# Loads by token tiles, scale loads behind the first spreads, and another order at a pair's end

### What is the reference?

```python
# x, ctx: (8, 512, 256) f32
def retention(Q, K, V):                    # 16 heads of 16
    q, k, v = xpos(split(Q)), xpos(split(K), downscale=True), split(V)
    scores = einsum('bhsd,bhtd->bhst', q, k) * D[None]   # D: causal decay mask
    return einsum('bhst,bhtd->bhsd', scores, v)          # back to (8, 512, 256)

x = x + tanh(g_xattn) * retention(_layernorm(x), ctx, ctx)
h = _layernorm(x)
for blk in range(3):                       # six quantised 256 x 256 layers with LoRA, rank 32
    y = _qlora_linear(h, layer 2*blk)      # (q / 7.5 - 1) * scale of 16 inputs, + bias, + lora
    y = gelu(_layernorm(y) * gamma + beta)
    h = _qlora_linear(y, layer 2*blk + 1) + h
return x + tanh(g_ffn) * h
```

### What was edited?

The first sequence's x and ctx come in two halves by token tiles, in turn with the tables. The queries of slot 0 are spread before the scales are loaded, the scales come in eight loads of 16 partitions each instead of two, and the weights are asked for by ACT after unit 4 instead of by SP at the start. The three bf16 parts of the bias are made on three partitions and put into their rows by nine DMAs; before, they were made on 65 partitions and copied by ACT. LoRA evacuations, dequantisation, the w1 additions and the split of w2 move between units. DVE writes the output of slot 1 after the first scores and around the first state of the next pair, and PE computes the scores of unit 1 before that. The diff, cut to its core:

```diff
-            load_x(0, 0)
-            load_tables(0, 0)
-            load_ctx(0, 0)
-            load_tables(0, 1)
-            for side in range(2):
-                load_tables(1, side)
+            def load_first(dst, src, half, done):
+                tiles = slice(T // 2 * half, T // 2 * (half + 1))
+                sp.dma_start(dst[:, 0, tiles], src[0][:, tiles]).then_inc(done, 16)
+
+            for half in range(2):
+                load_first(x, x_v, half, x_in[0] if half else x_first)
+                load_tables(half, 0)
+                load_first(ctx, ctx_v, half, ctx_in[0] if half else ctx_first)
+                load_tables(half, 1)
             load_x(0, 1)
             load_ctx(0, 1)
-            sp.dma_start(q_int[:, :, :], q_d).then_inc(q_in, 16)
             sp.wait_ge(two_zero, 1)
-            spread_half(0, 0, 0)
-
+            spread_queries(0, 0)
             groups = P // GROUP
-            for k in range(NF):
-                sp.dma_start(w_scale[:, k, :],
-                             scale_d[k * groups:(k + 1) * groups].unsqueeze(1).broadcast_to([groups, GROUP, LAYERS * D])
-                             ).then_inc(scale_in[k], 16)
-            spread_half(0, 0, 1)
-            spread_queries(0, 1)
+            for g in range(groups):
+                sp.dma_start(w_scale[g * GROUP:(g + 1) * GROUP],
+                             scale_d.rearrange("(k g) o -> g k o", k=NF)[g].unsqueeze(0).broadcast_to(
+                                 [GROUP, NF, LAYERS * D])).then_inc(scale_in, 16)
+            spread_half(0, 1, 0)
+            sp.wait_ge(rows_zero, 1)
+            sp.wait_ge(bias_rounded, BIAS_PARTS)
+            for j in range(BIAS_PARTS):
+                for b in range(BLOCKS):
+                    sp.dma_start(bias_rows[PAIR_W * j:PAIR_W * j + 1, b], bias_parts[b:b + 1, j]).then_inc(bias_set, 16)
+            spread_half(0, 1, 1)
...
                 if p == 0:
-                    scale_w2(BLOCKS - 1)
-                    for b in range(BLOCKS - 1):
-                        w2_less_high(b)
+                    for b in range(1, BLOCKS):
+                        scale_w2(b)
                 elif more:
                     prepare_k(p + 1, 0, 0)
                 inverse_std(p, ln_event(0, 1, 0))
+                if p == 0:
+                    w2_less_high(0)
                 if more:
                     prepare_k(p + 1, 0, 0 if p == 0 else 1)
                 inverse_std(p, ln_event(0, 1, 1))
+                if p == 0:
+                    w2_less_high(1)
...
             pool.memset(q_two[:, :, :, :, :].rearrange("p s f j n -> p (s f j n)"), 0.0).then_inc(two_zero, 1)
+            for j in range(BIAS_PARTS - 1):
+                bias_less_row(j)
             pool.wait_ge(half_set, 1)
             pool.wait_ge(eps_set, 1)
             pool.wait_ge(gate_tanh, 1)
-            for s in range(SLOTS):
-                gate_rows(0, s)
-            for k in range(NF):
-                pool.wait_ge(scale_in[k], 16)
+            gate_rows(0, 0)
+            gate_rows(0, 1)
+            pool.wait_ge(scale_in, 16 * (P // GROUP))
             for b in range(BLOCKS):
                 scale_weight(2 * b, w1_scaled)
-            for b in range(BLOCKS - 1):
-                bias_less_row(b)
-                scale_w2(b)
+            scale_w2(0)
...
             def bias_part(j):
 
-                act.activation(bias_h[:, :, :], bias_f, ACT.Copy).then_inc(bias_rounded, 1)
-                act.wait_ge(bias_rounded, j + 1)
-                act.activation(bias_rows[32 * j:32 * j + 1], bias_h[32 * j:32 * j + 1], ACT.Copy).then_inc(bias_set, 1)
-
-            def evacuate_lora(turn):
-
-                for l in range(LORA_ROWS * turn, LORA_ROWS * (turn + 1)):
+                if j:
+                    act.wait_ge(bias_rest, j)
+                act.activation(bias_parts[:, j], bias_f, ACT.Copy, scale=-1.0).then_inc(bias_rounded, 1)
+
+            def evacuate_lora(layers):
+
+                for l in layers:
...
             def prepare_beside_first(u):
 
-                if u in (2, 4):
-                    act.wait_ge(bias_rest, u // 2)
-                    bias_part(u // 2)
-                if u in (3, 5):
-                    centre_w1((u - 3) // 2)
-                if u in (4, 5, 6):
-                    split_w2(u - 4)
-
-            act.wait_ge(const_in, 16)
-            act.activation(v_pair[:, :, :, :, :, :].rearrange("p s k h a e -> p (s k h a) e"),
-                           const[:, 0:HD].unsqueeze(1).broadcast_to([P, SLOTS * CHUNKS * HEADS, HD]),
+                if 1 <= u < 1 + BLOCKS:
+                    dequantise(2 * u - 1)
+                if u in (4, 6):
+                    centre_w1(u // 2 - 2)
+                if u in (5, 6):
+                    split_w2(u - 5)
+
+            act.wait_ge(eps_set, 1)
+            act.activation(v_pair[:, 0].rearrange("p k h a e -> p (k h a) e"),
+                           eps[:, 0:1].unsqueeze(1).broadcast_to([P, CHUNKS * HEADS, HD]),
                            ACT.Copy, scale=0.0).then_inc(v_zero, 1)
-            act.wait_ge(bias_centred, BLOCKS)
-            act.wait_ge(bias_set, 1)
+            act.dma_start(la[0:LORA_ROWS * RANK], la_d).then_inc(lora_in, 16)
+            act.dma_start(lbt[0:LORA_ROWS * RANK], lbt_d).then_inc(lora_in, 16)
+            act.wait_ge(bias_mean, 2)
+            act.activation(bias_f, bias_f, ACT.Identity, bias=bias_mv[0:BLOCKS, 0:1], scale=-1.0).then_inc(bias_centred, 1)
+            act.wait_ge(bias_centred, 1)
             bias_part(0)
             act.wait_ge(gate_in, 16)
             act.activation(tanh_gate[:, :], gate[:, :], ACT.Tanh).then_inc(gate_tanh, 1)
+            for j in range(1, BIAS_PARTS):
+                bias_part(j)
             act.activation(table[:, :], gate[:, :], ACT.Gelu)
+            act.wait_ge(const_in, 16)
             for u in range(UNITS):
                 evacuate_qk(0, u, bank[6 + u % 2])
+                if u == T:
+                    act.dma_start(q_int[:, :, :], q_d).then_inc(q_in, 16)
                 if u == 1:
                     act.wait_ge(v_zero, 1)
-                    spread_values(0, 0)
-                if u in (2, T + 1):
-                    evacuate_lora(u // T)
-                if u in (T, UNITS - 2):
-                    act.wait_ge(q_in, 16)
-                    for l in (0, 2, 4) if u == T else (1, 3, 5):
-                        dequantise(l)
+                    act.wait_ge(ctx_first, 16)
+                if u in (1, 2):
+                    spread_values(0, 0, range(u - 1, u))
+                if u == 3:
+                    evacuate_lora(range(2))
+                if u == 4:
+                    evacuate_lora(range(2, LAYERS))
+            act.wait_ge(q_in, 16)
+            for l in (0, 2, 4):
+                dequantise(l)
+            act.wait_ge(v_two_zero, 1)
             act.wait_ge(vec_in, 16)
...
                 for u in range(UNITS):
                     s, t = u // T, u % T
                     if u == 0:
+                        if p >= 1:
+                            output(p - 1, 1, range(0, 1))
                         evacuate_state(p, 0, 0)
+                        if p >= 1:
+                            output(p - 1, 1, range(1, 2))
                     if u + 1 < UNITS:
                         evacuate_scores(p, u + 1, 0)
                     if t < T - 1:
@@ -724,8 +753,11 @@
                         evacuate_state(p, (u + 1) // T, NC * ((u + 1) % T))
                     if u >= 1:
                         x1_statistics(p, u - 1)
-                    if p == 0 and 1 <= u < UNITS - 1:
-                        add_lora((u - 1) // NF, (u - 1) % NF)
+                    if p == 0 and u == 3:
+                        for k in range(NF):
+                            add_lora(0, k)
+                    if p == 0 and u in (4, 5):
+                        add_lora(1, u - 4)
...
+                        if p == 0 and e == 0:
+                            for k in range(NF):
+                                add_lora(BLOCKS - 1, k)
...
-                output(p, 1)
-
-            def centre_bias():
+                if not more:
+                    output(p, 1)
...
-                    pe.wait_ge(t_ev, 3 * UNITS * (p + 1))
+                    pe.wait_ge(t_ev, 3 * UNITS * (p + 1) if p else 3 * (UNITS - 1))
                     if p >= 1:
-                        pe.wait_ge(o_ev, 2 * SLOTS * p)
+                        pe.wait_ge(o_ev, 2 * SLOTS * p - 1)
...
             def pair(p, more):
-                if p == 0:
-                    scores(p, 0)
                 for u in range(UNITS):
                     s, t = u // T, u % T
                     update_state(p, s, NC * t)
-                    if u + 1 < UNITS:
+                    if u + 1 < UNITS and (u >= 1 or p == 0):
                         scores(p, u + 1)
                     out_from_state(p, u, 0)
+                    if u == 0:
+                        out_from_scores(p, u)
```

(88 more changed lines are left out.)

### Where does the old version spend its time?

One profiled execution on the slowest core, in us unless ns is written; L12 is line 12 of the kernel. 1 busy time (PEld: TensorE's weight loads), 2 busy tenths in 40 slices (PEclk: granted clock), 3 DMA queues, 4 the chain that ended last, 5 costly groups with the idle time before them and its releaser, 6 DMA issues.

```text
span 370.6 us, 9353 instructions
## 1 busy us (share of the span) xinstructions
PE 336.6 (91%) x3784; PEld 273.3 (74%) x3784; DVE 247.9 (67%) x665; ACT 225.3 (61%) x456; POOL 191.3 (52%) x292
## 2 busy tenths in 40 slices
PE   0776889999999899999999899999999999999994
PEld 0565777778778788778877688778877788878772
DVE  5695497656575786756666676756666786565664
ACT  3896257767768623667868423667868524664560
POOL 4220958897869014787778013787778012412210
PEclk9999899999999999999999999999999999999999
DMA  7976003300000503300101403300101400000003
GB/s 232 381 204 155 20 2 117 115 0 23 21 16 15 157 4 118 113 2 19 38 2 28 145 5 115 115 0 14 41 5 29 144 4 4 0 3 0 0 2 113
DMA packets 20073, 23.36 MB, mean 63 GB/s; under 512 B 1853, under 2 KB 18365, under 8 KB 19902
## 3 DMA queue, kind: packets, MB, share of 16 engines
q1 hardware_dynamic: 19296, 22.03, 19.6%
q10 hardware_dynamic: 734, 0.74, 0.8%
HBM read 14.37 MB, written 4.19 MB: 50 GB/s over the span
## 4 chain that ended last, share of the span: by engine, by line
PE 67%; DVE 13%; DMA 6%; ACT 6%; POOL 3%; issue 2%; SPq 1%; DVEq 0%; ACTq 0%; POOLq 0%
PE bank L992 9%; PE bank L848 9%; PE bank L953 8%; PE bank L961 8%; PE bank L906 5%; PE bank L998 5%; PE bank L887 5%; PE bank L869 4%; PE bank L979 4%; DMA q_two<-qT 3%; DVE st L633 3%; DMA tab<-in_tables 3%; PE bank L916 3%; PE bank L952 2%; DVE u_lo L690 2%
## 5 line engine op out<-in xcount | busy, mean ns | idle before, releaser
L296 POOL TENSOR_TENSOR ve<-mv,eps 128x2 f32<-128x2 f32 x64 | 12.8, 200 | 113.0 <-DVE mv L639 112.6
L633 DVE BATCH_NORM_STATS2 st<-bank 128x6 f32<-128x256 f32 x96 | 36.4, 421 | 42.1 <-PE bank L961 42.1
L408 ACT ACTIVATE zn<-bank,rs 128x256 f32<-128x256 f32 x96 | 40.6, 478 | 31.8 <-POOL rs L298 31.5
L953 PE MATMUL bank<-w,h 128*128 128x256 f32 x192 | 56.5, 380 | 0.0
L961 PE MATMUL bank<-w,h 128*128 128x256 f32 x192 | 54.5, 379 | 0.0
L662 DVE TENSOR_TENSOR sT<-bank,const 128x512 f32<-128x512 f32 x64 | 43.2, 685 | 14.3 <-PE bank L848 14.0
L417 ACT ACTIVATE u_exact<-bank 128x256 f32<-128x256 f32 x32 | 12.3, 384 | 60.3 <-PE bank L906 60.3
L298 POOL TENSOR_TENSOR rs<-ve,minus_half 128x2 f32<-128x2 f32 x64 | 45.0, 704 | 5.0
L439 ACT ACTIVATE u_hi<-bank,vec 128x512 fp32r<-128x512 f32 x48 | 35.0, 789 | 13.2 <-PE bank L979 13.2
L992 PE MATMUL bank<-u_hi,w_hi 128*128 128x512 f32 x96 | 41.8, 435 | 0.5 <-ACT u_hi L439 0.5
L697 DVE SCALAR_TENSOR_TENSOR h<-bank,vec,h 128x512 f32<-128x512 f32 x48 | 33.7, 745 | 11.1 <-PE bank L998 10.8
(11 more groups left out here) (87 smaller groups left out, 676.3 us busy)
## 6 DMA issues: line engine op xcount, KB each, us to landing
x<-in_x SPq DMA_DIRECT2D x8, 512.0 KB, 3.6
ctx<-in_ctx SPq DMA_DIRECT2D x8, 512.0 KB, 4.8
q_two<-qT SPq DMA_DIRECT2D x64, 64.0 KB, 2.0
out<-zn SPq DMA_DIRECT2D x8, 512.0 KB, 3.8
tab<-in_tables SPq DMA_DIRECT2D x4, 512.0 KB, 10.5
q_int<-in_qweights SPq DMA_DIRECT2D x1, 1536.0 KB, 15.0
shared<-in_scales SPq DMA_DIRECT2D x2, 768.0 KB
zn<-in_bias ACTq DMA_DIRECT2D x1, 195.0 KB
```

Of the source, the lines that this page charges most:

```text
L408: act.activation(zn[:, s, 2 * d + i, :], bank[2 * s + d][:, i * D:(i + 1) * D], ACT.Identity, scale=rs[:, s, d, i:i + 1]).then_inc(zn_read ...
L633: dve.bn_stats(st[:, s, d, i, :], src(s, d, i)).then_inc(ln_st, 1)
L953: pe.matmul(out, hT[s][:, 0, t * P:(t + 1) * P], w1[:, blk, 0, :], start=False, stop=False, skip_group_check=True)
```

### How long did it take before?

| | |
|---|---|
| time, median of 3 runs | 376.19 us (370.51 to 377.23) |
| profiled execution | 372.48 us, span 370.6 us |
| busy | PE 336.6 us (91%), DVE 247.9 (67%), ACT 225.3 (61%), POOL 191.3 (52%) |
| chain that ended last | PE 67%, DVE 13%, DMA 6%, ACT 6%, POOL 3% |
| granted clock of TensorE | 0.994 |

### Faster or slower?

Run time went up by 2.6%.

| | before | changed |
|---|---|---|
| time, median of 4 runs | 376.34 us (370.51 to 377.23) | 383.11 us (380.58 to 385.98) |
| ratio | | 1.0263 (95%: 1.0197 to 1.033) |
| profiled span | 370.6 us | 378.7 us |
| mean granted clock | 0.994 | 0.974 |

The interval of the ratio lies wholly above 1, so the kernel is slower, but it doesn't settle whether by more than 2%.

The account below looks back on a forecast made before the run. The prediction took loads to bound the first pair's start and PE the rest. It summed 7 us net at the start and 3.5 us at pair ends to 10.5 us off 376.2: 365 us, range 357 to 372.

Parts of the forecast that it names:

- the forecast gain: Whole kernel: 7 us net at the start and 3.5 us at pair ends, 10.5 us off 376.2.
- a risk for the first linear layer: First linear layer: late w1 holds it, part of the strongest case against, a hold of 12 us, kernel then about 378 us.
- the scores of unit 2: Start: slot 0's spreads go ahead of the scales, so these scores begin near 28 us, about 9 us earlier.
- The term of 2 us: Start: scales, nine bias rows and late weights press on slot 1's spreads and the w1 additions; 2 us given back.
- its way to the other side: Scale loads and bias rows hold slot 1's spreads, late w1 the first linear layer, for 12 us; kernel about 378 us.
- the 7 us of the forecast: Start: unit 2's scores about 9 us earlier, 2 us given back for crowding, 7 us net.
- The tables: Ahead of the first k product: 1.5 MB instead of 2 MB queued, 2 us less of the 10.22 us wait.
- The pair's end: Pair ends: PE's scores run during DVE's output, so about 1.2 us go, three times: 3.5 us.

### Why was the prediction wrong?

The forecast was 365 us, faster by 11; the kernel became slower, 383.11 us against 376.34 (ratio 1.0263). Two causes make the difference, one that ate the forecast gain and one that made most of the loss. The forecast was 10.5 us less; the profiled span grew by 8.1 us (370.6 to 378.7). Of these 18.6 us, 8.9 lie in the start (forecast 7 us shorter, measured 1.9 us longer) and 9.7 behind it.

**The loss: weight preparation moved onto the path of the first pair's layers.** The prediction had no term for this: it put the layers at nothing, as PE bounds the rest, and saw late weights only as a risk for the first linear layer. The change has ACT round block 2's second weight behind a gelu instead of in the attention. POOL, which works in order, waits 4.5 us for it, and the next pair's rotations and a normalisation that PE needs stand behind. ACT waits 5.8 us for that normalisation and PE 3.2 us for ACT, to 104.8 us, and the clock is at half from 102.9 to 109.7 us. With that rounding alone put back into the attention the ratio to the kernel before was 1.0138 (1.0057 to 1.0219) instead of 1.0263 (1.0197 to 1.033). The same edit on top of scales in two loads, timed together, took the kernel from 380.0 to 374.44 us. In both pairs of traces the first pair's layers took 66.1 us instead of 72.5 (64.9 before). This is the main cause of the slowdown. Two smaller parts of the same kind, 1.75 us of w1 additions on DVE behind the first residual and POOL's subtractions between two normalisations, cost 1.6 us by the traces: with both moved back, and a centring on ACT one step earlier, the layers took 64.5 us. The parts of that edit were not told apart.

**The lost gain: the wait was moved, not removed.** The prediction let the scores of unit 2 (third of the eight units of 128 tokens) begin 9 us earlier and gave back 2 us for crowded DMA engines. They began 5.2 us earlier, at 33.1 instead of 38.3 us: they no longer waited for their spread queries (queries copied by DMA into the layout that the scores read), but for PE's own work ahead of them, which begins with rotations of DVE that end at 25.9 us. The term of 2 us was mis-sized: 7.1 us were given back, as the start ended 1.9 us later than before instead of 7 us earlier. 1.5 MB of scales come at only about 130 to 150 GB/s, whether on half of the DMA engines or all.

The queries of slot 1, the pair's second sequence, are spread behind the scales. With the scales in two loads that spread took 16 us from issue to landing, and the wait for slot 0's queries had become one for slot 1's. In the changed kernel, with eight loads, it took about 12.5 us, but PE had by then stopped for 6.3 us of another cause (below), which hid most of that wait. The prediction named this hold of slot 1's spreads, with late weights for the first linear layer, as its way to the other side; the first half of it came, and it stood in the sum at 2 us.

And the idle time came dearer: before, PE idled 2.5 us and then had half clock for 3.4 us; changed, it idled 6.3 us and had half clock for 10.2 us. With the loads in two and the rounding put back the ratio to the kernel before was 1.0111 (374.44 us); with half of the scales left out as well it was 0.9719 (364.31 us), with no such wait and at full clock. There the start ended 8.2 us earlier than before, and 9.1 us earlier than with all scales: the 7 us of the forecast could be had, and the scales held them back. The weights (1.5 MB, from 22.8 to about 31 us) land in the same stretch; their part was not tested apart.

**Eight loads instead of two: a stop of its own, over the same stretch.** With scales in eight loads of 16 partitions PE stopped in mid-group (6.3 us, and 4.4 us in a second kernel with such loads); with two loads it did not, but waited 5.3 us for the spread. So this form cost little by itself: with it put back the ratio was 1.0222 (380.0 us) instead of 1.0263, the two intervals overlapping.

The number of engines is shown by the DMA share, 0.97 to 1.13 against 0.48 to 0.57. The Trainium skill, "DMA: Bandwidth & Descriptors", section "Why a DMA increments its semaphore by 16 and not by 1", states that a DMA runs on the largest number of engines up to 16 that divides the outermost sizes; 8 groups or 16 rows outermost agree with these shares.

That PE lacked its own instructions in that stop is the likeliest reading. The profile names no semaphore for it; both kernels stopped after the same 218 matmuls, 1.5 us apart; and the first packet of the instruction queue q8 began at 37.9 and 37.3 us, inside the stops, and at 29.3 and 29.9 us with two loads, where PE did not stop. That the scales on all 16 engines held this packet up fits these four traces, but no run isolates it. The Trainium skill, "Runtime: NRT & Kernel Launch", section "Instruction fetch mechanics", states that sequencers refill by DMA in blocks of 16 KiB; the profile's instruction queue q8 agrees, with 30 packets and 0.49 MB.

**The tables.** With less queued ahead of it the forecast was 2 us less wait ahead of the first k product; it came 1.0 us earlier (11.59 instead of 12.60 us).

**The pair's end.** At the end of each of the first three pairs PE waited for DVE's output; the forecast was that 1.2 us of scores beside it would go, three times, 3.5 us. The mechanism was right, the output left the chain, but ACT's spreading of the next values then ended last. The traces give 2.5 us for three ends; the kernel before with this alone took 372.31 us, ratio 0.9964 (0.9912 to 1.0017), so the runs don't settle the size.

**Still open:** how long half clock lasts after an idle stretch. It was 3.0 us with 1.5 us idle, 3.4 us with 2.5 us idle, 6.8 to 13.7 us with 4.1 to 6.3 us idle, and differed by 3.4 us between two kernels with nearly the same start. Slot 1's spreads ahead of the scales were not tried. Each trace is one execution, and of the changed kernel it is the fastest of four (380.58 us; the slowest took 385.98 us at a granted clock of 0.956), so how far half clock reaches in the others is not known.

### What carries over to other kernels?

When a load is moved behind a transfer on the chain, ask what the next transfer behind it is, and whether its own rate has changed: a slow load in order on a queue is only passed on to the next consumer. Before work is moved "off the attention" into a later stage, look there for in-order engines: one 0.7 us rounding late on ACT cost 6.4 us of the first layers by way of POOL and the clock. An idle stretch of PE costs more than itself: 6.3 us of it brought 10.2 us of half clock, 7.4 us of them with PE at work. As 16 matmuls of the scores take 2.01 us at half clock and 1.09 us at full, that is an estimated 3 to 4 us on top.

### What did the runs show of the hardware?

- Rows of 6 KB read by 16 partitions each came at 129 to 153 GB/s on 16 DMA engines and at 132 to 140 GB/s on 8, while x, ctx, tables and weights came at 394 GB/s before (10 to 20 us). More engines brought nothing.
- In the five starts with a wait or stop of 4.1 us or more the clock fell while PE was idle. In the kernel before it fell within 0.1 us of PE's return after 2.5 us idle, and with only the new order at a pair's end 0.8 us after its return from 1.5 us idle. It rose only after PE had been at work again for 3.4 us (before), 3.8 us (only the new order at a pair's end), 4.2 us (both put back, additions and POOL's order moved too), 7.4 us (changed), 9.1 us (scales in two loads and rounding back), 9.6 us (scales in two loads alone) and some 13 us (rounding back alone).
- Idle time alone doesn't foretell it: ahead of the last transposes of the start PE idled 1.45 us in six kernels, and in one (rounding back alone) the clock was then at half from 26.4 to 29.8 us, in the others not.
- Broadcast loads on all 16 engines came, in both kernels that had them, with a PE that stopped between two matmuls of one group, for 6.3 and 4.4 us, at the same instruction and with a late first packet of queue q8 (37.9 and 37.3 us); on 8 engines, in six kernels, it never did.
